# A recommendation tower: tables loaded in transfers of 112 and 13 rows, ids in three parts, another order of VectorE's first work

## The diff under test

Each table comes in two transfers, of partitions 0 to 111 and 112 to 124. The ids of a pair come in three transfers with a semaphore each, the first ahead of the tables, the others between them; the row numbers go first. VectorE makes three one-hots, splits three tables, and goes on with one-hot and split by turns. ScalarE rounds four tables ahead instead of two. Ids of the second pair are loaded ahead of the layers' weights; the sum of two weights (`w1d`) and ScalarE's wait for the biases move behind the first pair's step. In `z`, the groups of 23 and 17 rows get a row more, whose weights are zero, so `z` has 128 rows instead of 126.

```diff
+EVEN_ROWS = KROWS // 16 * 16
...
-ZROWS = sum(last for _, last in COLUMN_GROUPS)
+GROUP_ROWS = [last + (last in (23, 17)) for _, last in COLUMN_GROUPS]
+ZROWS = sum(GROUP_ROWS)
...
-        ids_loaded = sem("ids_loaded")
+        ids_loaded = [sem(f"ids_loaded{i}") for i in range(K1H // ONEHOT_SLOTS)]
...
-            return (z[first_row[c]:first_row[c] + hi, 0:hi - lo + 1, begin:end, :, :],
-                    blocks[0:hi, lo - 1:hi, begin:end, :, :])
+            return (z[first_row[c]:first_row[c] + GROUP_ROWS[c], 0:hi - lo + 1, begin:end, :, :],
+                    blocks[0:GROUP_ROWS[c], lo - 1:hi, begin:end, :, :])
...
-            def load_ids(pair):
-                sp.dma_start(ids[:, :], ids_onehot[bass.ds(pair, 1), :].broadcast_to([128, K1H * PAIR])
-                             ).then_inc(ids_loaded, 16)
+            def load_ids(pair, part):
+                width = ONEHOT_SLOTS * PAIR
+                sp.dma_start(ids[:, part * width:(part + 1) * width],
+                             ids_onehot[bass.ds(pair, 1), part * width:(part + 1) * width].broadcast_to([128, width])
+                             ).then_inc(ids_loaded[part], 16)
+
+            def load_all_ids(pair):
+                for part in range(len(ids_loaded)):
+                    load_ids(pair, part)
...
-            load_ids(0)
             sp.dma_start(row_idx[0:KROWS, :], row_index).then_inc(row_idx_loaded, 16)
+            load_ids(0, 0)
...
-                sp.dma_start(table_raw[k], tables[ONEHOT_FIELDS[k]].rearrange("(p t) d -> p t d", t=KTS[k])
-                             ).then_inc(table_loaded[k], 16)
+                table = tables[ONEHOT_FIELDS[k]].rearrange("(p t) d -> p t d", t=KTS[k])
+                for begin, end in ((0, EVEN_ROWS), (EVEN_ROWS, KROWS)):
+                    sp.dma_start(table_raw[k][begin:end, :, :], table[begin:end, :, :]).then_inc(table_loaded[k], 16)
 
             for k in range(RAW_SLOTS):
                 load_table(k)
+                if k in (1, 3):
+                    load_ids(0, (k + 1) // 2)
             sp.dma_start(ident[:, :], identity).then_inc(ident_loaded, 16)
             for k in range(RAW_SLOTS, K1H):
                 load_table(k)
             sp.dma_start(dense[:, :], dense_t).then_inc(dense_loaded, 16)
+            sp.wait_ge(onehot_made, K1H)
+            load_all_ids(1)
             sp.dma_start(w1z[0:ZROWS, :, :], w_pairs).then_inc(w1z_loaded, 16)
...
             sp.dma_start(b2s[:, :], b2).then_inc(tail_weights_loaded, 16)
-            sp.wait_ge(onehot_made, K1H)
-            load_ids(1)
...
             def make_onehot(s, k, first):
-                dve.wait_ge(ids_loaded, 16 * (s + 1))
+                if k % ONEHOT_SLOTS == 0:
+                    dve.wait_ge(ids_loaded[k // ONEHOT_SLOTS], 16 * (s + 1))
...
                         make_onehot(s + 1, k, False)
-
+                if first:
+                    dve.wait_ge(w1ab_loaded, 16)
+                    dve.tensor_tensor(w1d[:, :], w1ab[:, 0, :], w1ab[:, 1, :], ALU.add).then_inc(w1d_ready, 1)
+
+            for k in range(ONEHOT_SLOTS):
+                make_onehot(0, k, True)
             for k in range(K1H):
-                make_onehot(0, k, True)
+                if k >= ONEHOT_SLOTS:
+                    make_onehot(0, k, True)
                 split_table(k)
 
-            dve.wait_ge(w1ab_loaded, 16)
-            dve.tensor_tensor(w1d[:, :], w1ab[:, 0, :], w1ab[:, 1, :], ALU.add).then_inc(w1d_ready, 1)
             over_pairs(dve, step)
...
-                act.wait_ge(table_loaded[k], 16)
+                act.wait_ge(table_loaded[k], 32)
...
                     fill_features(s + 1)
-
-            for k in range(2):
+                if first:
+                    act.wait_ge(tail_weights_loaded, 64)
+
+            for k in range(RAW_SLOTS - 1):
                 round_table(k)
             for k in range(K1H):
-                if k + 2 < K1H:
-                    round_table(k + 2)
+                if k + RAW_SLOTS - 1 < K1H:
+                    round_table(k + RAW_SLOTS - 1)
                 copy_lookup(0, k)
...
             place_dense(0)
-            act.wait_ge(tail_weights_loaded, 64)
             over_pairs(act, step)
```

More of the change, by code:

```diff
@@ L177, in bank_blocks @@
                     blocks[0:NEIGHBOURS, :, u, j, col:col + GRAMS_PER_BANK])
-        first_row = [sum(last for _, last in COLUMN_GROUPS[:c]) for c in range(SHIFTS)]
+        first_row = [sum(GROUP_ROWS[:c]) for c in range(SHIFTS)]
         def packed_rows(c, begin, end):
             lo, hi = COLUMN_GROUPS[c]
-            return (z[first_row[c]:first_row[c] + hi, 0:hi - lo + 1, begin:end, :, :],
-                    blocks[0:hi, lo - 1:hi, begin:end, :, :])
+            return (z[first_row[c]:first_row[c] + GROUP_ROWS[c], 0:hi - lo + 1, begin:end, :, :],
+                    blocks[0:GROUP_ROWS[c], lo - 1:hi, begin:end, :, :])
         @block.sync
         def _(sp):
-            def load_ids(pair):
-                sp.dma_start(ids[:, :], ids_onehot[bass.ds(pair, 1), :].broadcast_to([128, K1H * PAIR])
-                             ).then_inc(ids_loaded, 16)
+            def load_ids(pair, part):
[6 more added lines that the diff above has]
+                    load_ids(pair, part)
             def value(x):
@@ L243, in step @@
                     sp.wait_ge(onehot_made, onehots)
-                    load_ids(next_ids)
+                    load_all_ids(next_ids)
             step(0, True, True)
@@ L619, in pair_weight_rows @@
     at = []
-    for lo, hi in COLUMN_GROUPS:
-        for left in range(hi):
+    for (lo, hi), group_rows in zip(COLUMN_GROUPS, GROUP_ROWS):
+        for left in range(group_rows):
             line = []
```

## The computation

```python
e = stack([tbl_f[ids[:, f]] for f in range(26)], axis=1)      # 2048 x 26 x 128
c = concatenate([dense[:, None, :], e], axis=1)               # 2048 x 27 x 128
g = einsum('bfd,bgd->bfg', c, c)[:, iu, ju]                   # 351 pairs above the diagonal
h = concatenate([dense, g, dense], axis=1)                    # 2048 x 607
h = maximum(h @ W_top1 + b_top1, 0)                           # 512
h = maximum(h @ W_top2 + b_top2, 0)                           # 256
y = h @ W_top3                                                # 1
```

## Baseline

| what | value |
|---|---|
| median of 3 runs | 397.53 us (397.32 to 399.44) |
| profiled execution: its own time / its span | 399.17 us / 397.4 us |
| TensorE (PE) busy | 349.0 us, 88% |
| GpSimd (POOL) busy | 263.1 us, 66% |
| VectorE (DVE) busy | 233.3 us, 59% |
| ScalarE (ACT) busy | 168.7 us, 42% |
| transfers | 38.70 MB, mean 97 GB/s |

### One profiled run, no edit

The page is one execution under the profiler, slowest core; times in us unless marked ns, Lnnn a source line. Parts: engine busy times, 40 slices in busy tenths (PEclk is TensorE's granted clock), DMA queues, the critical chain, the costliest instruction groups (busy, mean ns, idle before and its releaser), DMA issues.

```text
span 397.4 us, 9874 instructions
## 1 busy us (share of the span) xinstructions
PE 349.0 (88%) x4036; PEld 324.7 (82%) x4036; DVE 233.3 (59%) x213; ACT 168.7 (42%) x361; POOL 263.1 (66%) x278
## 2 busy tenths in 40 slices
PE   0267357669999999999999999999999999999996
PEld 0267357569988998899988998899989988999895
DVE  3577352678564774579275939394848665782020
ACT  1123144523445344454545444544463455345542
POOL 5787777376777777777777777777777777740010
PEclk9995758889999999999999999999999999999999
DMA  5447777224432325232522351235224332310010
GB/s 185 159 157 205 191 196 229 75 58 92 106 116 54 89 68 163 52 74 67 170 53 67 78 172 53 61 84 165 60 53 91 99 126 53 83 48 2 18 23 3
DMA packets 15395, 38.70 MB, mean 97 GB/s; under 512 B 5968, under 2 KB 7484, under 8 KB 14225
## 3 DMA queue, kind: packets, MB, share of 16 engines
q0 software_dynamic: 8768, 17.85, 18.2%
q1 hardware_dynamic: 6609, 20.60, 17.0%
HBM read 35.34 MB, written 0.01 MB: 89 GB/s over the span
## 4 chain that ended last, share of the span: by engine, by line
PE 77%; DMA 10%; SPq 9%; DVE 3%; issue 1%; ACT 1%; DVEq 0%
PE x_bank L466 34%; PE g_bank L505 15%; PE x_bank L537 9%; PE t_bank L480 7%; DMA blocks<-tbl 6%; PE x_bank L552 6%; PE x_bank L525 3%; DMA b2s<-b 3%; SPq L215 2%; SPq L218 2%; DVE onehot L306 2%; PE x_bank L562 2%; SPq L217 1%; SPq L263 1%; PE g_bank L537 1%; SPq L219 1%
## 5 line engine op out<-in xcount | busy, mean ns | idle before, releaser
L277 POOL DMA_INDIRECT rows<-tbl,index x272 | 261.6, 962 | 92.0 <-issue 80.8
L466 PE MATMUL x_bank<-onehot,table_hi 125*128 125x256 f32 x624 | 163.3, 299 | 35.2 <-DVE table_lo L298 34.0
L306 DVE TENSOR_TENSOR onehot<-ids,row_number 125x2048 fp32r<-125x2048 int32 (+1 forms) x72 | 173.0, 2459 | 14.4 <-PE x_bank L466 11.1
L466 PE MATMUL x_bank<-onehot,table_lo 125*128 125x256 f32 x624 | 159.2, 293 | 0.0
L466 PEld LDWEIGHTS x_bank<-onehot,table_hi 125*128 125x128 f32 x624 | 125.8, 202 | 37.4 <-issue 36.9
L466 PEld LDWEIGHTS x_bank<-onehot,table_lo 125*128 125x128 f32 x624 | 126.0, 202 | 0.0
L320 DVE COPY blocks<-g_bank 26x208 f32<-26x208 f32 x128 | 46.6, 364 | 99.9 <-PE g_bank L505 91.1
L404 ACT ACTIVATE features<-x_bank 128x256 f32<-128x256 f32 x72 | 45.5, 632 | 89.2 <-PE x_bank L466 86.3
L505 PEld LDWEIGHTS g_bank<-features 128*58 128x58 f32 x2048 | 59.7, 136 | 16.7 <-issue 8.5
L505 PE MATMUL g_bank<-features 128*58 128x52 f32 x2048 | 63.2, 220 | 9.0 <-DVE blocks L320 3.4
L371 ACT ACTIVATE blocks<-g_bank 26x208 f32<-26x208 f32 x128 | 43.2, 338 | 31.3 <-PE g_bank L505 25.6
(11 more groups left out here) (28 smaller groups left out, 79.4 us busy)
## 6 DMA issues: line engine op xcount, KB each, us to landing
ids<-ids_onehot SPq DMA_DIRECT2D x8, 1152.0 KB
rows<-tbl,index POOLq DMA_INDIRECT x272
blocks<-tbl SPq DMA_DIRECT2D x6, 500.0 KB
blocks<-tbl SPq DMA_DIRECT2D x3, 625.0 KB
dense<-dense_t SPq DMA_DIRECT2D x1, 1024.0 KB, 31.9
w1z<-w_pairs SPq DMA_DIRECT2D x1, 756.0 KB
z<-blocks SPq DMA_DIRECT2D x7, 78.0 KB
hidden<-w_dense SPq DMA_DIRECT2D x1, 512.0 KB, 26.4
```

Source lines behind the costliest of these rows:

```text
L277: pool.indirect_dma_start(out=rows[u][:, n, :], out_offset=None, in_=tables[GATHER_FIELDS[n]], in_offset=bass.IndirectOffsetOnAxis(ap=inde ...
L306: dve.tensor_tensor(onehot[k % ONEHOT_SLOTS][0:KROWS, :, :], ids[0:KROWS, PAIR * k:PAIR * (k + 1)].unsqueeze(1).broadcast_to([KROWS, KTS[k ...
L466: last_mm = pe.matmul(x_bank[k % 2][:, 0:PAIR], table[0:KROWS, kt, :], onehot[k % ONEHOT_SLOTS][0:KROWS, kt, :], start=kt + part == 0, sto ...
```

## Measured

Faster: a run takes 5.4% less time than it did.

The change makes the kernel faster: 376.6 us in the median of four runs (373.94 to 378.69), against 398.28 us for the kernel before, run on the same chips. The ratio is 0.9457, with a 95% interval of 0.9396 to 0.9518.

A forecast was written before the change was run, and what follows sets the result against it. Table arrival was taken to bound the first stage, the gathers' room the gain: 21.9 us of waits and perhaps 3 more, together about 25, less 3 for crowding; 397.5 - 21.5 = 376 us, 8 in 10 between 370 and 386.

The forecast's parts named there:

- The arrival of tables sets the end of the first stage: In the first 65 us, late tables, not VectorE's own 34 us of work, set the stage's end at 63.96 us.
- VectorE's 21.9 us of waits go: In the first stage, tables arrive faster than VectorE consumes them, so its 21.9 us of waits go.
- VectorE's earlier start against new waits: Smaller first ids and earlier row numbers start VectorE sooner; set against new waits, as the fourth one-hot needs the first lookup.
- Moving the bias wait and the weights' sum behind the first pair: Before ScalarE's first block copy, its 4.11 us bias wait and VectorE's weight sum move back: perhaps 3 us more.
- about 25 us of room at the end: At the last gather, 19 us before TensorE's transposes, plus about 6 us of GpSimd idle that may come back.
- 3 us of which crowding takes: Faster tables crowd the gathers, so 3 us were taken off the gain.
- the 6 us that were forecast: Of GpSimd's 92.0 us idle, 11.2 isn't its own issue gap; about 6 us may come back.
- put at 2 us: The last gather's rows were estimated to land some 2 us after its issue ends at 354.06 us.

## Looking back

### Why the prediction was right

The main cause of the 21.7 us (398.28 to 376.6) is the number of rows in the tables' transfers, which decides over how many of the 16 engines a transfer is spread. With the 112 and 13 rows put alone into the kernel before, and everything else left as it was, the kernel took 375.7 us against 398.2. With everything else of the change but 115 and 10 rows, it took 396.2 us. In the stretch from 10 to 28 us the queue that brings the tables used 28.7% of the 16 engines' time before and 83.6% after.

The Trainium skill (DMA: Bandwidth & Descriptors, "Why a DMA increments its semaphore by 16 and not by 1") lets a transfer use the largest number up to 16 that divides its rows. The trace agrees: by this rule a transfer of 125 or 115 rows goes over 5 engines and one of 112 over 16, and the queue used 4.6, 5.4 and 13.4 engines' worth of time. The semaphore events of a table agree too: 6, 17 and 30, which are 5 + 1, (5 + 1) + (10 + 1) and 16 + (13 + 1).

Point by point:

- *The arrival of tables sets the end of the first stage.* Right. ScalarE waited 46.4 us for tables, VectorE 21.9 us behind ScalarE; after the change 23.3 and 1.8 us.
- *VectorE's 21.9 us of waits go, so its last split ends near 42 us instead of 63.96.* Right in kind, 3.7 us too much in the profiled execution, where it ended at 45.74 us. The prediction set VectorE's earlier start against new waits, as if they were equal. VectorE started its first one-hot only 0.7 us earlier (8.02 us, before 8.73), one-hots waited 3.1 us for lookups that free their buffers, and 1.8 us of the old waits stayed. Part of this differs from execution to execution: with the same order of work but the moved waits put back, the last split ended at 43.22 us.
- *Moving the bias wait and the weights' sum behind the first pair gives 3 us more.* This step failed, though the time it stood for did come. From the last split to the second pair's first lookup it took 23.2 us before and 18.9 after, but with the moves put back it took 18.8, and the kernel took 375.5 us, no more than with them. The waits were the tables' lateness over again: SyncE, which issues tables and weights in order, issued the weights from 33 to 63 us; with fast tables they were issued by 37 us and had landed when they were needed.
- *The gathers have about 25 us of room at the end, 3 us of which crowding takes.* The bound was right, but the changed kernel didn't reach it. GpSimd's last gather ended 5.2 us earlier (348.88 instead of 354.06), near the 6 us that were forecast, and its rows landed at 350.41 us, 1.5 us after that (put at 2 us). TensorE transposed the last groups from 352.51 us and did not wait for rows there, so some 2 us of room were left.

So the mechanism of the tables was forecast rightly, but that 376 us was met so closely is in part luck. The forecast's terms add up to 21.9 + 3 - 3 = 21.9 us; it took off 21.5 without saying where the 0.4 us went. The profiled execution ended 20.9 us earlier. VectorE's part gave 3.7 us less than forecast, the way to the second pair gave 1.3 more (4.3 instead of 3, and not through the moves), the 3 us set aside for the gathers weren't taken, and 1.6 us went in the last stage, where TensorE's granted clock was lower (below).

That the order, the ids in parts, the moved waits and the 128 rows of `z` bring nothing is shown for this kernel with fast tables: the kernel with none of them took 375.7 us, and with the moved waits or the orders put back alone it took 375.5 and 375.9. They couldn't have brought much. Before the change 21 us lay between the last gather's issue and the transposes of its rows; after it 3.6 us are left, and the landing takes 1.5 us or more of them. In the run with the 112 and 13 rows alone the last gather's issue ended at 349.28 us, its rows landed at 352.19, and TensorE stood 0.4 us waiting for them. To go much lower, the gathers have to be shortened; that wasn't tried.

### What to carry to other kernels

Look at the share of the engines that a queue uses while something waits for it. Here the queue of the tables used 29% of 16 engines' time, about five engines, and cutting its transfers at another row, with the same bytes to bring, repaired it. Where rows don't divide by 16, a part that does and a rest are worth a try; more transfers aren't the point, since two of 115 and 10 rows brought almost nothing. When a late transfer is repaired, waits behind it in the same issuing queue can go with it, as here, so don't count them as gains of a second change without a test. And look up which stream (here the gathers) has the next room, for it caps what is left to win.

### What the runs showed of the hardware

- With fewer engines per transfer, issuing took longer too. Five table transfers of 125 rows kept SyncE 10.03 us in the kernel before; ten of 112 and 13 rows took it 5.14 us when they were put in alone and 4.69 us in the changed kernel, but ten of 115 and 10 rows took 15.13 us.
- The last gather's rows landed 1.5 to 1.7 us after the end of its issue in five of the six traces, and 2.9 us after it in the run with the 112 and 13 rows alone. With the orders put back, a gather near 50 us, when the transfer engines were almost full, landed 5.9 us after the end of its issue.
- In the profiled execution after the change the last stage ran partly at the lower of TensorE's two levels (1.2 and 2.4 GHz). The windows of that stage give, in the column before the last two, a granted clock of 1.00 and then 0.72 (columns: stretch, length us, busy us and count of each engine, PEclk, DMA share, GB/s). Six matmuls on `g_bank` took 1.28 us there, where the kernel before needed 0.67 us at a clock of 1.00. Just ahead of it TensorE had waited 1.9 us for `z` after the change and 1.8 us before. With the moved waits put back the clock also fell there, to 0.69; with the orders put back, after a wait of 1.9 us, it stayed at 1.00. What decides it isn't settled. In the four runs of the changed kernel, the two near 378.5 us had a mean granted clock of 0.982, those of 373.94 and 374.92 us 0.995 and 0.991.

```profile
362.00:366.00 4.00, 2.35 (x21) 2.15 (x19) 0.00 (x0) 1.10 (x3) 0.00 (x0) 1.00 0.14 27
366.00:372.00 6.00, 5.73 (x34) 5.33 (x35) 0.00 (x0) 1.61 (x5) 0.00 (x0) 0.72 0.00 0
```
